# One more 128x128 product on TensorE in each of 24 slots of a four-layer tower on eight cores

## The chip, the cores and the metric

The kernel runs on the 8 cores of one Trainium2 chip, cores 0 to 3 on one die and 4 to 7 on the other. Each core computes its own 8 of 64 images in the later stages. Time is device time in microseconds (us) of the slowest core; several runs are given by their median. TensorE is called PE, VectorE DVE, ScalarE ACT, GpSimd POOL and SyncE SP, as in the profile. PEld is PE's loading of stationary operands.

## The reference, cut to what matters

64 images go through a token stage (a wavelet transform, resized to 64 tokens of 64 features) and then four layers, each a mixer and a mixture of experts, all with residual sums in fp32:

```python
h = tok(x)
h = h + attn_0(layernorm(h));  h = h + moe_0(layernorm(h))   # gated causal scores; routing by image means
h = h + attn_1(layernorm(h));  h = h + moe_1(layernorm(h))   # softmax attention
h = h + attn_2(layernorm(h));  h = h + moe_2(layernorm(h))   # decayed sums over the tokens
h = h + attn_3(layernorm(h));  h = h + moe_3(layernorm(h))   # masked linear attention of 8 heads
```

A mixture scores the experts for each token, keeps the best two, and sums `weight * (gelu(t @ w1[e] + b1[e]) @ w2[e] + b2[e])` over the two (relu in layer 3). Layer 0 routes by the mean over an image's tokens instead, and its softmax takes in a load over all 64 images. No value that the change adds enters any of this.

## The kernel before

The front (to about 160 us) computes tokens, the layer-0 mixer's scores and the image means of all images on every core; a short routing part follows (`pooled_pe` and its fellows), which ends with the weights of layer 0's experts. Behind it each core keeps its own 8 images, in two groups g = 0, 1 of 256 tokens (`MG = 2`, `TJ = 2` tiles of 128 partitions, `GC = 128` columns), and works through four blocks n = 0 to 3.

This last part is a fixed order of 176 slots. A planner, run when the kernel is built, lays three kinds of work into the slots:

- the experts' steps, numbered k = 0 to 87 over (n, g, c). `expert_up` (L1382) multiplies a chunk of the first weights with the group's tokens into one of three PSUM banks (`ZBANKS`, columns 0 to 255), ACT applies the activation (L1411), and two slots later `expert_down` (L1393) multiplies with the second weights; DVE adds the result, weighted, to the sum (L1436);
- the mixers, as threads per block and group (`a0_pe` to `a3_pe` on PE, likewise for the other engines), which step from offset to offset;
- the norms behind a block (`finish_dve`, `finish_pool`).

Every engine runs the slots in order and waits on semaphores; nothing is skipped. In a slot PE runs `expert_up` first, then `expert_down` of the step two slots earlier, then the threads. A mixer's banks come from a ring of three (5 to 7), apart from `ZBANKS`.

What lies in the slots that the change touches: steps k = 13, 14 and 15 (the last of block 0, group 1) go up in slots 20, 21 and 22, and their down products are in slots 22 to 24. No expert goes up again until slots 38 to 41 (k = 16 to 19, block 1, group 0), with down products in slots 40 to 43. Between them lies mixer 1 of the two groups: for g = 0 transposes (L1529) in slot 23, queries' and values' products (L1625, L1631) in 24, scores (L1640) in 25, transposes (L1647) in 27, outputs (L1657) in 28, tokens for the experts (L529) in 35, logits (L1542) in 36; for g = 1 the same in slots 30, 31, 34, 36, 38, 42 and 43. ACT copies or exponentiates between these steps, DVE takes maxima, sums and norms, and POOL computes the norms' reciprocal roots (L419). Mixer 2 follows behind slot 47, with its products L1749 at about 216 us (g = 0) and 226 us (g = 1); block 2's experts begin in slot 81 and mixer 3 with L1886 at about 255 us.

`s_up` counts `expert_up`s, `s_hact` activations and `s_down` `expert_down`s. An `expert_up` of step k >= 3 waits for `s_hact` of k - 2, which frees its bank.

Of the kernel before, what the change touches and what calls it, by code (L numbers as in the profile page):

```python
# [36 lines left out]
def build(nc, a, out):  # L37
    ctx = ExitStack()
    with ctx:
# [3 lines left out]
        def sem(name):  # L43
            return ctx.enter_context(nc.semaphore(name))
# [22 lines left out]
        PS = ctx.enter_context(nc.psum_tensor("PS", [P, 8, 512], F32))  # L67

        w = {}
# [57 lines left out]
        def w1_part(n, low, c, count=1):  # L127
            first = 2 * FIRST_CHUNK[n] + low * NCH[n] + c
            return WSPLIT[:, first:first + count, :].rearrange("p c m -> p (c m)")
# [11 lines left out]
        ZBANKS, YBANKS, IB = (0, 1, 2), (3, 4), 7  # L141
# [104 lines left out]
        STEPS = [(n, g, c) for n, g in BLOCKS for c in range(NCH[n])]  # L246
# [30 lines left out]
        def threads(eng, mixers, finish):  # L277
            drains = eng is not nc.tensor
            out = [Thread(("finish", n, g), finish(eng, m, n, g), drains) for m, (n, g) in enumerate(BLOCKS)] if finish else []
            for n, g in BLOCKS:  # L280
                if mixers[n] is not None:
                    out.append(Thread((n, n, g), mixers[n](eng, g), drains))
            return out
# [53 lines left out]
        s_b1, s_b1a = sem("b1_of_2_projected"), sem("b1_of_2_prepared")  # L337
# [4 lines left out]
        s_up, s_hact, s_down = sem("expert_up"), sem("expert_activated"), sem("expert_down")  # L342
# [171 lines left out]
        def own_base_pe(pe):  # L514
            b = ring.claim(pe, ("base", 0, 0), [(own_base, 1)])
            for g in range(MG):
                for j in range(TJ):
                    ins = nc.tensor.matmul(PS[:, b, block(TJ * g + j, D)], XS[:, g, block(j, P)].bitcast(F32), w["II"][:, :],
                                           start=True, stop=True)
            ins.then_inc(own_turned, 1)  # L520
# [78 lines left out]

        def pooled_pe(pe):
            for q in range(NQ):
                ring.wait_drained(pe, ("xm", 0, q))
            nc.tensor.matmul(PS[0:64, IB, 0:8], MEANS[:, :], w["rw_0"][:, :], start=True, stop=True).then_inc(s_logits, 1)
            own_pe(pe, (NQ - 1,))
            pe.wait_ge(s_probs, 1)
            nc.tensor.matmul(PS[0:64, IB, 0:8], w["ones64"][:, 0:64], RT[0:64, 0, 0, :], start=True, stop=True).then_inc(s_load, 1)

        def spread_images_pe(pe):
            pe.wait_ge(s_imgw, 1)
            nc.tensor.matmul(PS[:, IB, 0:8 * OI], w["ones64"][:, :], IMGW[:, :, :], start=True, stop=True).then_inc(s_wb, 1)
# [750 lines left out]
        def expert_up(pe, k):  # L1364
            n, g, c = STEPS[k]
            if c == 0 and n == 0:
                ring.wait_drained(pe, ("own", 0, 0))
            if c == 0 and n > 0:
                ring.wait_drained(pe, ("tokens", n, g))
            if g == 0 and c == 0:  # L1370
                if n == 3:
                    pe.wait_ge(s_wsplit3, 8)
                    pe.wait_ge(s_last, 16 * len(last))
                else:
                    pe.wait_ge(s_wsplit, (1, 2, 10)[n])
                if n == 0:
                    pe.wait_ge(s_b1a, 1)
                    pe.wait_ge(s_aw, 1)
            if k >= 3:
                pe.wait_ge(s_hact, k - 2)  # L1380
            for low in range(2):
                ins = nc.tensor.matmul(PS[:, ZBANKS[k % 3], 0:2 * GC], w1_part(n, low, c), XS[:, g, :], start=low == 0, stop=low == 1)  # L1382
            ins.then_inc(s_up, 1)

        def expert_down(pe, k):
            n, g, c = STEPS[k]
            pe.wait_ge(s_hact, k + 1)
            if k >= 2:
                pe.wait_ge(s_scaled, TJ * OUTPUTS_BEFORE[k - 1])
            start = n != 2 or c % 2 == 0  # L1390
            stop = n != 2 or c % 2 == 1
            for j in range(TJ):
                ins = nc.tensor.matmul(PS[:, YBANKS[Y_OF[k] % 2], block(j, P)], HB[:, k % 3, block(TI * (j % 2) + j // 2, P)], down_weights(n, c),  # L1393
                                       start=start and j == 0, stop=stop, skip_group_check=True)
            ins.then_inc(s_down, 1)
# [609 lines left out]

        def blocks_pe(pe):
            running = threads(pe, (a0_pe, a1_pe, a2_pe, a3_pe), None)
            for t in range(SLOTS):
                if t == SPREAD_AT:
                    spread_images_pe(pe)  # L2010
                k = STEP_IN.get(t)
                if k is not None:
                    expert_up(pe, k)
                if t == BASE_AT:
                    own_base_pe(pe)
                if t - DOWN_AFTER in STEP_IN:
                    expert_down(pe, STEP_IN[t - DOWN_AFTER])
                for thread in running:
                    thread.run(t)
# [39 lines left out]
        @block_.tensor  # L2059
        def _(pe):  # L2060
            front_pe(pe)
            pooled_pe(pe)
            blocks_pe(pe)
# [160 lines left out]
```

## Time and profile before

| | |
|---|---|
| time, median of 3 runs | 315.26 us (314.6 to 315.54) |
| profiled execution | 314.46 us, span of its slowest core 312.7 us (core 7) |
| spans of the 8 cores | 307.1, 312.5, 309.0, 312.1, 305.5, 311.4, 311.9, 312.7 us |
| mean granted TensorE clock of the 8 cores | 0.875, 0.866, 0.876, 0.882, 0.863, 0.860, 0.861, 0.845 |
| PE busy | 243.2 us, 78% of the span, 2762 products and as many loads |
| DVE, ACT, POOL busy | 198.2, 166.9, 90.0 us |

A granted clock of 1 is 2.4 GHz, 0.5 is 1.2 GHz. The span runs from the first to the last instruction of a core. A busy PE is not PE at its peak: products are pipelined, and the durations of neighbours overlap, so what a product costs in a dense stream is read from start to start. Idle time in front of an instruction is named with the instruction that ended it; where that one had long been done, it was another wait of the same instruction.

### The profile page before, as it was taken

Reading aid. Unit: us, or ns where it says so; the run is one execution under the profiler, and the core shown is the slowest. Engines: PE = TensorE matmul, PEld = TensorE weight load, DVE = VectorE, ACT = ScalarE, POOL = GpSimd, SP = SyncE. Lnnn points to the kernel's source line nnn. Section 1 sums busy time; section 2 is a strip of 40 time slices with the busy share of each in tenths; the row PEclk is TensorE's granted clock in tenths of the full one; section 3 lists DMA queues with packets and bytes.
Section 4 is the critical chain, followed back from the end, with each engine's and each line's share of the span. In section 5 each row is a group of like instructions: output and inputs, shape, how many; then the busy total and the mean of one; then the engine's idle time right before and its main releaser. Section 6 shows DMA issues by size and latency. Waiting matters only on the chain.

```text
span 312.7 us, 7162 instructions; the slowest of 8 cores (305.5 to 312.7 us)
## 1 busy us (share of the span) xinstructions
PE 243.2 (78%) x2762; PEld 178.3 (57%) x2762; DVE 198.2 (63%) x601; ACT 166.9 (53%) x272; POOL 90.0 (29%) x98
## 2 busy tenths in 40 slices
PE   0463876979998978739896995798669899799792
PEld 0120342656766544415596984576449887787692
DVE  0020334649788999996456688696665644766874
ACT  1020112577878999989745564517335554544451
POOL 7000022237578754496020271010122000001010
PEclk9995579788999997995975699555556999999998
DMA  6999999900010287300313000000000000000000
GB/s 155 275 256 234 244 239 217 218 27 2 14 28 6 53 186 224 92 0 2 136 28 110 3 1 0 3 0 0 0 3 0 2 0 3 1 2 0 0 12 8
DMA packets 11537, 21.78 MB, mean 70 GB/s; under 512 B 7264, under 2 KB 8560, under 8 KB 10352
## 3 DMA queue, kind: packets, MB, share of 16 engines
q1 hardware_dynamic: 11504, 21.33, 27.4%
q8 instruction: 22, 0.36, 0.5%
q14 instruction: 11, 0.09, 0.1%
HBM read 19.88 MB, written 0.39 MB: 65 GB/s over the span
## 4 chain that ended last, share of the span: by engine, by line
PE 42%; DVE 27%; issue 11%; ACT 7%; DMA 5%; POOL 4%; SPq 2%; POOLq 0%; DVEq 0%; ACTq 0%
PE PS L1393 10%; DMA IMAGES<-in_x 5%; DVE BIG L1070 5%; PE PS L1382 5%; DVE XT L1070 5%; PE PS L1126 3%; ACT XT L1105 2%; PE PS L877 2%; PE PS L946 2%; PE PS L497 2%; DVE HO L1436 1%; SPq L1338 1%; PE PS L980 1%; DVE XS L546 1%; PE PS L670 1%
## 5 line engine op out<-in xcount | busy, mean ns | idle before, releaser
L1393 PE MATMUL PS<-p_w,BIG 128*128 128x128 f32 x352 | 61.9, 305 | 5.7 <-DVE XO L1436 1.9
L1393 PEld LDWEIGHTS PS<-p_w,BIG 128*128 128x128 f32 x352 | 52.5, 213 | 9.8 <-ACT BIG L1411 8.0
L1411 ACT ACTIVATE BIG<-PS,p_b 128x256 f32<-128x256 f32 x88 | 40.2, 473 | 30.9 <-PE PS L1382 30.0
L1382 PE MATMUL PS<-XS,WSPLIT 128*128 128x256 f32 x176 | 44.0, 351 | 2.1 <-DVE XS L546 2.1
L1105 ACT ACTIVATE BIG<-BIG 128x1408 f32<-128x1408 f32 (+3 forms) x22 | 34.7, 1596 | 6.9 <-DVE BIG L1070 6.6
L1105 ACT ACTIVATE XT<-XT 128x1408 f32<-128x1408 f32 (+3 forms) x22 | 34.5, 1598 | 1.5 <-DVE XT L1070 1.5
L1382 PEld LDWEIGHTS PS<-XS,WSPLIT 128*128 128x128 f32 x176 | 30.0, 221 | 5.2 <-DVE XS L546 2.2
L1070 DVE TENSOR_TENSOR BIG<-p_w,PS 128x1024 f32<-128x1024 f32 (+4 forms) x32 | 32.1, 1042 | 1.0 <-ACT p_w L1015 1.0
L1070 DVE TENSOR_TENSOR XT<-p_w,PS 128x1024 f32<-128x1024 f32 (+4 forms) x29 | 30.0, 1072 | 2.2 <-PE PS L1126 2.2
L877 PE MATMUL PS<-IMAGES,p_rowmap 112*32 112x448 f32 x112 | 17.0, 737 | 17.8 <-DMA IMAGES<-in_x 17.8
L1126 PE MATMUL PS<-XT,p_w 128*32 128x64 f32 (+7 forms) x512 | 22.1, 313 | 6.1 <-ACT XT L1105 3.9
L1070 POOL TENSOR_TENSOR XT<-p_w,WORK 128x640 f32<-128x640 f32 (+3 forms) x15 | 22.4, 1498 | 14.5 <-PE PS L1126 14.5
L1126 PE MATMUL PS<-BIG,p_w 128*32 128x64 f32 (+7 forms) x512 | 21.3, 303 | 6.1 <-ACT BIG L1105 6.1
L396 POOL TENSOR_TENSOR LNS<-LNS,HALFPOW 128x8 f32<-128x8 f32 x5 | 8.7, 1733 | 52.2 <-DVE LNS L387 52.2
L419 POOL TENSOR_TENSOR SMALL<-MV,HALFPOW 128x2 f32<-128x2 f32 x10 | 7.0, 701 | 57.8 <-DVE MV L408 57.6
L1126 PEld LDWEIGHTS PS<-XT,p_w 128*32 128x32 f32 x512 | 12.9, 121 | 13.7 <-ACT XT L1105 8.5
L1070 POOL TENSOR_TENSOR BIG<-p_w,WORK 128x768 f32<-128x768 f32 (+2 forms) x12 | 17.7, 1478 | 9.9 <-PE PS L1126 6.5
L1436 DVE SCALAR_TENSOR_TENSOR HO<-PS,BIG,HO 128x64 f32<-128x64 f32 x64 | 14.3, 277 | 9.7 <-PE PS L1393 9.1
L1126 PEld LDWEIGHTS PS<-BIG,p_w 128*32 128x32 f32 x512 | 12.3, 114 | 12.9 <-ACT BIG L1105 7.8
L877 PEld LDWEIGHTS PS<-IMAGES,p_rowmap 112*32 112x32 f32 x112 | 4.1, 141 | 24.7 <-issue 17.9
L910 DVE COPY BIG<-PS 128x448 f32<-128x448 f32 x4 | 2.5, 624 | 24.5 <-PE PS L877 14.8
L1436 DVE SCALAR_TENSOR_TENSOR XO<-PS,BIG,XO 128x64 f32<-128x64 f32 x64 | 14.9, 277 | 3.9 <-PE PS L1393 3.5
(255 smaller groups left out, 418.8 us busy)
## 6 DMA issues: line engine op xcount, KB each, us to landing
IMAGES<-in_x SPq DMA_DIRECT2D x7, 1568.0 KB, 22.4
p_w<-in_w SPq DMA_DIRECT2D x2, 1024.0 KB, 5.7
XT<-in_x SPq DMA_DIRECT2D x1, 1568.0 KB, 28.8
p_w<-in_w SPq DMA_DIRECT2D x2, 544.0 KB, 5.2
LNB<-XA SPq DMA_DIRECT2D x32, 32.0 KB, 5.2
p_w<-in_w SPq DMA_DIRECT2D x3, 256.0 KB, 3.7
p_w<-in_w SPq DMA_DIRECT2D x1, 512.0 KB, 3.6
p_w<-in_w SPq DMA_DIRECT2D x1, 288.0 KB, 3.6
```

Source lines behind the costliest of these rows:

```text
L396: nc.gpsimd.tensor_tensor(deviation, stat(st, 2, g, n), HALFPOW[:, 0:n], ALU.pow).then_inc(S["rstd"], 1)
L419: nc.gpsimd.tensor_tensor(stat(st, 3, g), MV[:, TJ * g:TJ * g + TJ, 1], HALFPOW[:, 0:TJ], ALU.pow).then_inc(S["rstd"], 1)
L497: ins = nc.tensor.matmul(turned[:, :, s2], XQ[q][:, 2 * s2:2 * s2 + 2, :].rearrange("p s e -> p (s e)"), w["own_of"][:, block(q, 64)], sta ...
L877: ins = nc.tensor.matmul(PS[32 * g:32 * g + 32, b, 0:448], w["rowmap"][:, c, :], images[0:112, 2 * g:2 * g + 2, c, :], start=c == 0, stop= ...
L946: ins = nc.tensor.matmul(PS[32 * r:32 * r + 32, bank, :], ZS[:, q, r, :, :].rearrange("p h i -> p (h i)"), weights, start=True, stop=stop, ...
L1070: return tensor_tensor(gate_half(x, half), u, c, ALU.add)
L1105: nc.scalar.activation(GATE[x % 4][:, 0:n], GATE[x % 4][:, 0:n], ACT.Sigmoid).then_inc(s_gate, 1)
L1126: ins = nc.tensor.matmul(score_half(q, half)[32 * g:32 * g + 32], w["w0"][:, k, :], gate[:, p - first + h, par], start=k == 0 and half == ...
L1382: ins = nc.tensor.matmul(PS[:, ZBANKS[k % 3], 0:2 * GC], w1_part(n, low, c), XS[:, g, :], start=low == 0, stop=low == 1)
L1393: ins = nc.tensor.matmul(PS[:, YBANKS[Y_OF[k] % 2], block(j, P)], HB[:, k % 3, block(TI * (j % 2) + j // 2, P)], down_weights(n, c), start ...
L1411: nc.scalar.activation(HB[:, k % 3, :], PS[:, ZBANKS[k % 3], 0:2 * GC], GELU[n], bias=w[f"b1_{n}"][:, c:c + 1]).then_inc(s_hact, 1)
L1436: nc.vector.scalar_tensor_tensor(out=acc, in0=PS[:, YBANKS[Y_OF[k] % 2], block(2 * j + i, D)], scalar=combine_weights(n, g)[:, j, e:e + 1] ...
```

## The change

In each slot t from 20 to 43, ahead of all other work of PE in that slot, `busy_blocks` waits on `s_hact` and then multiplies the 128x128 identity with itself (fp32) into columns 384 to 511 of the bank that the next `expert_up` will use. These columns are read by nobody. The wait is for the count that this next `expert_up` also waits for; `following` is that step's number. No other engine's program changes.

```diff
--- before.py
+++ after.py
@@ -599,6 +599,20 @@
 
 
 
+
+        BLOCK_BUSY = {20: 1, 21: 1, 22: 1, 23: 1, 24: 1, 25: 1, 26: 1, 27: 1, 28: 1, 29: 1, 30: 1, 31: 1, 32: 1, 33: 1, 34: 1,
+                    35: 1, 36: 1, 37: 1, 38: 1, 39: 1, 40: 1, 41: 1, 42: 1, 43: 1}
+
+        def busy_blocks(pe, t, k):
+            count = BLOCK_BUSY.get(t, 0)
+            if not count or k in (1, 2) or k >= len(STEPS):
+                return
+            if k == 0:
+                pe.wait_ge(s_b1a, 1)
+            else:
+                pe.wait_ge(s_hact, k - 2)
+            for _ in range(count):
+                nc.tensor.matmul(PS[:, ZBANKS[k % 3], 384:512], w["I"][:, :], w["I"][:, :], start=True, stop=True, skip_group_check=True)
 
         def pooled_pe(pe):
             for q in range(NQ):
@@ -2005,12 +2019,15 @@
 
         def blocks_pe(pe):
             running = threads(pe, (a0_pe, a1_pe, a2_pe, a3_pe), None)
+            following = 0
             for t in range(SLOTS):
                 if t == SPREAD_AT:
                     spread_images_pe(pe)
+                busy_blocks(pe, t, following)
                 k = STEP_IN.get(t)
                 if k is not None:
                     expert_up(pe, k)
+                    following = k + 1
                 if t == BASE_AT:
                     own_base_pe(pe)
                 if t - DOWN_AFTER in STEP_IN:
```

## Rows read from the trace of the kernel before

**Rows 1.** The page: its head, and the shares of the chain by engine.

```profile
span 312.7 us, 7162 instructions; the slowest of 8 cores (305.5 to 312.7 us)
...
PE 42%; DVE 27%; issue 11%; ACT 7%; DMA 5%; POOL 4%; SPq 2%; POOLq 0%; DVEq 0%; ACTq 0%
```

**Rows 2.** Stretches of core 7: length, busy us of each engine (instructions), granted clock, DMA.

```profile
190.00:195.00 5.00, 1.53 (x24) 0.81 (x22) 4.25 (x22) 2.53 (x6) 1.40 (x2) 1.00 0.00 0
195.00:212.00 17.00, 14.12 (x74) 11.47 (x75) 13.92 (x75) 6.88 (x20) 2.09 (x3) 0.50 0.01 1
...
236.00:240.00 4.00, 4.00 (x22) 3.80 (x21) 1.82 (x10) 1.57 (x6) 1.94 (x5) 0.57 0.00 0
...
292.00:296.00 4.00, 2.05 (x16) 1.71 (x15) 3.66 (x20) 1.77 (x5) 0.00 (x0) 1.00 0.00 0
```

**Rows 3.** Timeline of core 7, PE, full clock: start, us, instruction, idle before.

```profile
186.02 0.72 PE L1382 MATMUL PS<-XS,WSPLIT 128*128 128x256 f32 x4
...
188.24 0.68 PE L1393 MATMUL PS<-p_w,BIG 128*128 128x128 f32 x4 [0.16 <-ACT BIG L1411]
...
192.15 0.33 PE L1647 MATMUL PS<-p_I,XT 128*128 128x128 f32 x1 [1.53 <-ACT XT L1680]
...
194.23 0.33 PE L1529 MATMUL PS<-p_I,XO 128*128 128x128 f32 x1 [1.05 <-DVE XO L424]
...
242.31 0.60 PE L1393 MATMUL PS<-p_w,BIG 128*128 128x128 f32 x4
242.67 0.48 PE L1382 MATMUL PS<-XS,WSPLIT 128*128 128x256 f32 x2
```

**Rows 4.** Timeline of core 7, PE, half clock.

```profile
198.26 1.02 PE L1542 MATMUL PS<-p_rw,XS 128*128 128x8 f32 x4 [1.00 <-DVE XS L546]
...
236.86 1.05 PE L1393 MATMUL PS<-p_w,BIG 128*128 128x128 f32 x4
237.57 0.77 PE L1382 MATMUL PS<-XS,WSPLIT 128*128 128x256 f32 x2
```

**Rows 5.** The chain that ended last, 212 to 242 us: start, us, what.

```profile
215.94 1.62 PE PS L1749 x4
217.56 0.86 PE PS L1393 x4
218.42 0.72 PE PS L1445 x2
219.14 1.17 PE PS L1393 x4
```

**Rows 6.** Stretches of core 3, columns as in rows 2.

```profile
216.00:220.00 4.00, 3.44 (x14) 2.84 (x14) 2.28 (x11) 3.95 (x5) 0.00 (x0) 0.72 0.00 0
220.00:224.00 4.00, 2.21 (x8) 1.27 (x10) 3.21 (x13) 0.86 (x5) 0.70 (x1) 0.70 0.00 0
```

**Rows 7.** Timeline of core 3, PE: the two groups of L1749.

```profile
215.85 1.62 PE L1749 MATMUL PS<-p_wkrv,XM 128*128 128x192 f32 x4 [0.23 <-POOL XM L1856]
...
225.28 1.62 PE L1749 MATMUL PS<-p_wkrv,XT 128*128 128x192 f32 x4 [0.76 <-POOL XT L1856]
```

**Rows 8.** Timeline of core 5, PE: L1749 and the first L1886.

```profile
214.69 1.62 PE L1749 MATMUL PS<-p_wkrv,XM 128*128 128x192 f32 x4 [0.22 <-POOL XM L1856]
...
224.73 1.62 PE L1749 MATMUL PS<-p_wkrv,XT 128*128 128x192 f32 x4 [0.76 <-POOL XT L1856]
...
253.48 1.71 PE L1886 MATMUL PS<-BIG,p_qh 64*128 64x128 f32 x16 [0.66 <-ACT BIG L1955]
```

**Rows 9.** A stretch of core 4, columns as in rows 2.

```profile
230.00:234.00 4.00, 4.00 (x24) 3.68 (x23) 2.23 (x9) 1.73 (x6) 1.58 (x4) 0.71 0.00 0
```

**Rows 10.** A stretch of core 5, columns as in rows 2.

```profile
234.00:238.00 4.00, 3.91 (x19) 3.77 (x19) 2.44 (x13) 1.78 (x5) 1.94 (x5) 0.51 0.00 0
```

**Rows 11.** Timeline of core 4, PE: second L1749 and first L1886.

```profile
218.57 1.62 PE L1749 MATMUL PS<-p_wkrv,XT 128*128 128x192 f32 x4 [0.75 <-POOL XT L1856]
...
247.58 1.71 PE L1886 MATMUL PS<-BIG,p_qh 64*128 64x128 f32 x16 [0.66 <-ACT BIG L1955]
```

## The prediction

> **What bounds the kernel now.** I read the page's head and its chain first: the slowest core's span is 312.7 us, PE carries 42% of the chain that ended last and DVE 27% [rows 1]. The profiled execution took 314.46 us, so 1.76 us lie outside the span; the median of the three runs, 315.26, is 0.80 above that execution, and I add differences to the median.
>
> Then I cut the slowest core (7) into short stretches, because the added products stand in slots 20 to 43 alone. In time these are about 186 to 207 us. They begin at the last three expert steps of block 0's second group and run over mixer 1 of both groups to the four expert steps of block 1's first group. In 190 to 195 us PE is busy 1.53 of 5 us, at the full clock; over 195 to 212 us the granted clock is 0.50, PE is busy 14.12 us of 17 at that level and DVE 13.92 us [rows 2]. So the clock falls from 2.4 to 1.2 GHz at about 195 us, right behind PE's sparsest stretch, and full clock is back only in 236 to 240 us (0.57 over those 4 us [rows 2]), in the dense expert steps of block 2. The reader is to see two things here. The change is small in PE work, but it stands exactly where PE thins out; and what it costs or brings must be read separately for each side of 195 us.
>
> **The change, part by part.** It removes and moves nothing. It adds 24 products of 128x128 with a wait in front of each.
>
> *The waits.* In slots 20 to 22 the added wait asks for the count that the expert step right behind it asks for itself. From slot 23 on it asks for activations that an expert_down of an earlier slot, ahead on PE, has waited for already. I cost them at nothing: nothing new can hold PE. Bound above: if one did wait, the rows behind it are PE's own steps, and the row with the longest such wait for an activation has 0.16 us [rows 3]. DMA, SP and POOL get no instruction, and no other engine waits for the added products.
>
> *One product.* No row is the identity by itself, but L1393 has the same shape and type, two instructions to a product. Start to start, four of them (two products) take 242.67 - 242.31 = 0.36 us at the full clock [rows 3] and 237.57 - 236.86 = 0.71 us at half [rows 4]. So one added product takes 0.18 or 0.355 us of PE's stream. If all 24 lay on the path this would be 4.3 us or 8.5 us; if all lay in idle time, nothing. Which it is goes by place.
>
> *Slots 20 to 24, full clock.* From the expert_up products at 186.02 on, PE runs up and down products nearly without a break; the only idle row is 0.16 us ahead of the down product at 188.24 [rows 3]. Five products are 0.90 us; that gap, and the wait for the accumulation that stands behind it, may take up 0.3 us of them (my estimate: about twice the gap). DVE's last accumulations of block 0 wait for these products, and DVE's order carries on from there to group 1's norm and to group 0's mixer. I take +0.6 us, between 0.4 and 0.9.
>
> *Slots 25 to 31.* PE stands idle 1.53 us ahead of the transpose at 192.15 and 1.05 us ahead of the one at 194.23 [rows 3]. Seven products are 1.3 us at full clock. They run as soon as they come to the head of the queue, while PE would wait for ACT or DVE, so that idle time is their cover: 0. Without the cover it would be 1.3.
>
> *Slots 32 to 36.* Three products come between the values and the scores of group 1 (L1640), one ahead of the transposes of group 0's tokens, one ahead of its logits (198.26). The last has 1.00 us of idle time to lie in [rows 4]. The other four are 0.7 us at full clock, where the shorter products ahead of them make room, and 1.4 us at half. At half clock the scores come about 1.07 us later; DVE takes them at once, and the token transposes behind them carry this to the logits. So 0 at the full clock, +1.0 at half. The place is within 2 us of the fall, on either side of it, so I take the middle, +0.5.
>
> *Slots 37 to 43.* Seven products, 2.5 us at half clock, lie beside DVE's routing and accumulations, which fill DVE in this stretch (13.92 of 17 us [rows 2]). PE has 17 - 14.12 = 2.9 us of idle time there, and 1.00 of it is spoken for. I take +0.3, between 0 and 1.2.
>
> *What a faster clock gives back.* Behind 195 us the chain holds little of PE until 215.94. There it holds 1.62, 0.86, 0.72 and 1.17 us of products, 4.4 us in all [rows 5]. L1393 at either level goes as 0.36 to 0.71, so full clock would take off about half, at most 2.2 us; I use 1.9. Core 3 has this by itself: its clock stands above half in 216 to 224 us (0.72 and 0.70 of 4 us each, so 1.76 + 1.60 = 3.4 us at the full level [rows 6]). Between its two L1749 groups lie 225.28 - 215.85 = 9.43 us [rows 7], against 224.73 - 214.69 = 10.04 on core 5 [rows 8]. So 3.4 us of full clock gave back 0.61 us there. Earlier, full clock would shorten the logits (1.02 us at half [rows 4]) by some 0.5.
>
> Does the clock stay up? The rows do not settle it. Seven products in 190 to 195 us thicken what PE does, but every wait remains, and there are still breaks. On some cores the fall then comes as before and full clock returns earlier, when slots 37 to 43 fill PE's stream; I expect that return for part of 203 to 215 us, worth -0.3 us, as most of that stretch is DVE's. The Trainium skill speaks against the change here: "TensorE: Matmul & The Clock Gate", section "A second HAM failure mode: psum-queue depth-cycling", says that PE pausing shortly between groups of matmuls, again and again, was enough to make the clock swing between its two levels. The trace agrees so far as the fall at 195 us follows many short waits; by that rule the sum would be that of the slower rival below, by the core-3 row that of the faster one.
>
> *What is halved later.* The rise behind 236 us tells what a delay is worth at the end. Core 4 rises at 230 + 4 - 4 x (0.71 - 0.5)/0.5 = 232.3 us [rows 9], 13.75 us behind its second L1749, core 5 by the same reckoning at 237.9 [rows 10], 13.2 behind its own. From L1749 to the first L1886 core 4 needs 29.01 and core 5 28.75 us [rows 8, 11]. So work that stands 0.55 us further along at the rise saves only 0.26 less: a delay, or a gain, that reaches the dense steps is about halved, as long as the rise stays at its own moment.
>
> *Sum.* 0.6 + 0 + 0.5 + 0.3 - 0.3 = +1.1 us up to block 2, halved: +0.5 us. Forecast 315.26 + 0.5 = 315.8 us, no change that can be told: a measurement of this kernel tells about 0.3%, 0.95 us, from none.
>
> **The rivals.** *Faster: the clock is held.* The added products keep PE at 2.4 GHz from 195 to about 219 us on all the slow cores. Then the toll is 0.6, the way back 0.5 + 1.9 = 2.4, together -1.8 us, and 313.5 us if nothing is halved, 314.4 if it is; I put it at 313.6, since an earlier arrival at the dense steps can also bring the rise forward. For it: in 292 to 296 us PE is busy only 2.05 of 4 us and the clock stays at 1.00 [rows 2], and core 3 shows that such a stretch can rise by itself. Against it: the slowest core sets the time, so one core that falls undoes it, and most of 195 to 212 is DVE's. The Trainium skill, "TensorE: Matmul & The Clock Gate", section "What's actually happening", has the low clock as the default, which activity lifts; by that rule the added products should lift it, as here.
>
> *Slower: the products are paid at half clock.* The fall comes as before and the clock does not return before block 2. The place is 196 to 212 us: 0.6 + 1.0 + 1.2 = 2.8 us. Halved it is +1.4; where it pushes the rise to a later moment, it is all paid and more. I put it at +2.1, 317.4 us. It decides once the delay at the dense steps is over about 1.5 us. For it: PE is busy 14.12 of 17 us in the half-clock stretch [rows 2]. Against it: denser PE is also what precedes every rise.
>
> *Nothing happens.* All products lie in idle time or are undone by the halving, and the clock is as before: 315.3 us.
>
> **How the numbers follow.** The forecast's own case (toll, part of it given back) 0.40, with its own range 315.2 to 316.9; the held clock 0.30; the paid half clock 0.20; nothing 0.10. The first reaches over 316.2 (+0.3%) in about three eighths. So faster 0.30; same 0.25 + 0.10 = 0.35; slower 0.15 + 0.20 = 0.35. The range goes to 313.2, a little beyond the gain not halved, and to 317.5, just over the slower rival, and leaves a tenth out on each side.
>
> **What would show it.** Right: 24 more products (48 matmul instructions); block 0's last down product some 0.6 us later; PE's idle time ahead of the transposes at 192.15 and 194.23 shorter, those waits still there; the clock still down on some cores behind 195 us, but up again for a stretch ahead of 215. Wrong, to the fast side: granted clock 1.00 from 195 to 219 us on cores 7, 1 and 6, and L1749 to L1749 near 9.4 us or less. Wrong, to the slow side: 0.50 throughout 200 to 212 us, logits over 1 us later, and the rise behind 240. What would make the sum wrong most easily is the halving: a rise that jumps to an earlier or a later moment moves the end by a us or more.

## The result, and the profile after

The changed kernel takes 317.71 us (median of 20 runs, 314.79 to 321.33), the one before 315.42 us beside it (20 runs, 313.98 to 318.97). The ratio is 1.0065 with a 95% interval of 1.0039 to 1.0092: slower by 2.05 us, between 1.2 and 2.9. On the prediction's base that is 315.26 x 1.0065 = 317.3 us. Runs in which the cores of one die took over 1% longer at a lower clock, or which lie over 1.5% above the fastest of their kernel, are left out of the ratios and of all means below, for either kernel (six of the 20 of the change).

The profiled execution took 315.89 us. The first lines of its page are the instruction count and the chain's shares by engine.

```profile
span 313.1 us, 7258 instructions; the slowest of 8 cores (305.5 to 313.2 us)
...
PE 40%; DVE 30%; issue 12%; ACT 5%; DMA 5%; POOL 4%; SPq 2%; POOLq 0%; DVEq 0%; ACTq 0%
```

7258 - 7162 = 96 instructions more: 48 matmul instructions, two to a product, and their 48 loads. PE's share of the chain is 40%, where it was 42% [rows 1]. The change is in neither line. It shows when one core is set beside another, for the cores no longer behave alike. Lines beyond 602 have moved by 14: L1529 is now L1543, L1542 L1556, L1749 L1763, L1886 L1900, L1393 L1407, L1411 L1425. The added products are L615.

Four rows of the kernel before that stand in no group above, core 7, PE (start, us, instruction, idle before): a down product of block 0 behind a pause, the last down product of block 0, the second group of L1886, and the last down products of the program.

```profile
184.91 0.68 PE L1393 MATMUL PS<-p_w,BIG 128*128 128x128 f32 x4 [0.70 <-ACT BIG L1411]
...
188.87 0.61 PE L1393 MATMUL PS<-p_w,BIG 128*128 128x128 f32 x4
...
276.99 1.71 PE L1886 MATMUL PS<-BIG,p_qh 64*128 64x128 f32 x16 [0.21 <-ACT BIG L1955]
...
305.20 1.95 PE L1393 MATMUL PS<-p_w,BIG 128*128 128x128 f32 x12
```

The same marks after the change, core 1, whose clock stays up until 206 us:

```profile
183.72 0.68 PE L1407 MATMUL PS<-p_w,BIG 128*128 128x128 f32 x4 [0.70 <-ACT BIG L1425]
...
193.54 0.33 PE L1543 MATMUL PS<-p_I,XO 128*128 128x128 f32 x1 [0.41 <-DVE XO L424]
...
194.82 0.94 PE L615 MATMUL PS<-p_I 128*128 128x128 f32 x6
...
197.57 0.61 PE L1556 MATMUL PS<-p_rw,XS 128*128 128x8 f32 x4 [0.79 <-DVE XS L546]
...
214.87 1.57 PE L1763 MATMUL PS<-p_wkrv,XM 128*128 128x192 f32 x4 [0.23 <-POOL XM L1870]
...
224.22 1.62 PE L1763 MATMUL PS<-p_wkrv,XT 128*128 128x192 f32 x4 [0.75 <-POOL XT L1870]
...
252.80 1.71 PE L1900 MATMUL PS<-BIG,p_qh 64*128 64x128 f32 x16 [0.66 <-ACT BIG L1969]
...
274.94 1.71 PE L1900 MATMUL PS<-BIG,p_qh 64*128 64x128 f32 x16 [0.21 <-ACT BIG L1969]
...
303.15 1.95 PE L1407 MATMUL PS<-p_w,BIG 128*128 128x128 f32 x12
```

Core 3, whose clock is down at 195 us for a short stretch:

```profile
194.86 0.33 PE L1543 MATMUL PS<-p_I,XO 128*128 128x128 f32 x1 [0.41 <-DVE XO L424]
...
196.59 1.65 PE L615 MATMUL PS<-p_I 128*128 128x128 f32 x6
...
200.16 0.61 PE L1556 MATMUL PS<-p_rw,XS 128*128 128x8 f32 x4 [0.75 <-DVE XS L546]
...
217.46 1.62 PE L1763 MATMUL PS<-p_wkrv,XM 128*128 128x192 f32 x4 [0.23 <-POOL XM L1870]
...
226.80 1.62 PE L1763 MATMUL PS<-p_wkrv,XT 128*128 128x192 f32 x4 [0.75 <-POOL XT L1870]
...
255.37 1.71 PE L1900 MATMUL PS<-BIG,p_qh 64*128 64x128 f32 x16 [0.66 <-ACT BIG L1969]
```

And core 4, whose clock is down from 188.8 to 199 us, and down again in block 3:

```profile
188.41 0.33 PE L1543 MATMUL PS<-p_I,XO 128*128 128x128 f32 x1 [0.41 <-DVE XO L424]
...
194.12 1.02 PE L1556 MATMUL PS<-p_rw,XS 128*128 128x8 f32 x4 [0.55 <-DVE XS L546]
...
211.84 1.62 PE L1763 MATMUL PS<-p_wkrv,XM 128*128 128x192 f32 x4 [0.22 <-POOL XM L1870]
...
221.88 1.62 PE L1763 MATMUL PS<-p_wkrv,XT 128*128 128x192 f32 x4 [0.76 <-POOL XT L1870]
...
250.45 1.71 PE L1900 MATMUL PS<-BIG,p_qh 64*128 64x128 f32 x16 [0.66 <-ACT BIG L1969]
...
272.59 1.71 PE L1900 MATMUL PS<-BIG,p_qh 64*128 64x128 f32 x16 [0.21 <-ACT BIG L1969]
...
302.31 1.95 PE L1407 MATMUL PS<-p_w,BIG 128*128 128x128 f32 x12
```

Read as differences from mark to mark, these rows give a table (us; "g1" and "g2" are the first and second group of a line, "transposes" is the second L1543):

| stretch | before | core 1, clock held | core 3, short fall | core 4, long fall |
|---|---|---|---|---|
| transposes to logits L1556 | 4.03 [rows 3, 4] | 4.03 | 5.30 | 5.71 |
| logits to L1763 g1 | 17.68 [rows 4, 5] | 17.30 | 17.30 | 17.72 |
| L1763 g1 to g2 | 10.04 [rows 8] | 9.35 | 9.34 | 10.04 |
| L1763 g2 to L1900 g1 | 28.75 to 29.01 [rows 8, 11] | 28.58 | 28.57 | 28.57 |
| L1900 g2 to the last group of down products | 28.21 | 28.21 | 28.22 | 29.72 |

Ahead of it all stands the toll of slots 20 to 24: from the down product behind the pause to the second transposes 193.54 - 183.72 = 9.82 us, where it was 194.23 - 184.91 = 9.32 [rows 3]. That +0.50 is on every core. Cores 0, 5 and 7 held their clock like core 1 until the logits were done, cores 2 and 6 had core 3's short fall. On all of them it fell once more between 201 and 213 us. Core 5 had no long fall, but did have the late one (31.64 us from L1900 g2 to the end of the last product; core 4 31.66, the other six 30.16 to 30.18).

What the falls are is seen in stretches. First the short fall on core 3 (length, busy us of PE, PEld, DVE, ACT, POOL, granted clock, DMA); a mean of 0.66 over 5 us means 3.4 us at half clock:

```profile
195.00:200.00 5.00, 4.38 (x34) 3.44 (x33) 2.79 (x13) 1.53 (x6) 0.70 (x1) 0.66 0.00 0
```

The long fall and the late fall on core 4, and between them the rise of its clock in block 2:

```profile
190.00:195.00 5.00, 4.45 (x28) 3.70 (x26) 1.99 (x7) 1.19 (x5) 0.34 (x1) 0.50 0.00 0
195.00:200.00 5.00, 5.00 (x33) 4.64 (x34) 4.34 (x25) 3.51 (x8) 0.00 (x0) 0.60 0.00 2
...
232.00:236.00 4.00, 3.76 (x24) 3.07 (x23) 2.46 (x13) 1.73 (x5) 1.95 (x5) 0.85 0.00 0
...
288.00:292.00 4.00, 2.04 (x13) 1.69 (x12) 3.27 (x18) 1.37 (x4) 0.00 (x0) 0.90 0.00 0
292.00:296.00 4.00, 4.00 (x23) 3.60 (x22) 1.80 (x8) 0.73 (x2) 0.00 (x0) 0.67 0.00 0
```

The same of core 1:

```profile
190.00:195.00 5.00, 3.59 (x43) 2.68 (x36) 3.98 (x20) 2.13 (x6) 1.62 (x3) 1.00 0.01 3
195.00:200.00 5.00, 4.21 (x45) 3.63 (x45) 3.47 (x18) 2.31 (x7) 0.47 (x1) 1.00 0.00 0
...
234.00:238.00 4.00, 4.00 (x23) 3.75 (x22) 2.19 (x12) 1.95 (x6) 1.94 (x5) 0.66 0.00 0
...
292.00:296.00 4.00, 3.23 (x24) 2.69 (x24) 3.09 (x15) 1.21 (x3) 0.00 (x0) 1.00 0.00 0
```

In its one profile, no core of the kernel before showed less than full clock in these pauses of block 3; there, 292 to 296 us of core 7 had 1.00 with PE busy 2.05 us [rows 2].

### The profile page after: what moved, and what is told of

Same layout as the page of the kernel before. It is cut to its first block, busy times and chain, and to the rows that moved or that the text cites. A ratio compares the mean times of both kernels' runs of the same rounds, so it can differ in the third digit from the quotient of the medians.

```text
span 313.1 us, 7258 instructions; the slowest of 8 cores (305.5 to 313.2 us)
## 1 busy us (share of the span) xinstructions
PE 239.6 (77%) x2810; PEld 176.9 (57%) x2810; DVE 198.2 (63%) x601; ACT 166.9 (53%) x272; POOL 90.0 (29%) x98
## 4 chain that ended last, share of the span: by engine, by line
PE 40%; DVE 30%; issue 12%; ACT 5%; DMA 5%; POOL 4%; SPq 2%; POOLq 0%; DVEq 0%; ACTq 0%
PE PS L1407 9%; DMA IMAGES<-in_x 5%; DVE BIG L1084 5%; PE PS L1396 4%; DVE XT L1084 4%; PE PS L1140 3%; PE PS L497 2%; ACT XT L1119 2%; DVE HO L1450 2%; PE PS L960 2%; PE PS L891 2%; SPq L1352 1%; PE PS L1154 1%; DVE XS L546 1%; PE PS L684 1%
## 5 line engine op out<-in xcount | busy, mean ns | idle before, releaser
L1407 PE MATMUL PS<-p_w,BIG 128*128 128x128 f32 x352 | 59.4, 296 | 7.4 <-ACT BIG L1425 2.9
L1425 ACT ACTIVATE BIG<-PS,p_b 128x256 f32<-128x256 f32 x88 | 40.3, 473 | 31.9 <-PE PS L1396 30.9
L1407 PEld LDWEIGHTS PS<-p_w,BIG 128*128 128x128 f32 x352 | 50.2, 204 | 11.4 <-ACT BIG L1425 9.0
L1396 PE MATMUL PS<-XS,WSPLIT 128*128 128x256 f32 x176 | 42.3, 336 | 2.1 <-DVE XS L546 2.1
L1396 PEld LDWEIGHTS PS<-XS,WSPLIT 128*128 128x128 f32 x176 | 28.4, 209 | 5.1 <-DVE XS L546 2.2
L1140 PE MATMUL PS<-XT,p_w 128*32 128x32 f32 (+7 forms) x512 | 22.0, 310 | 7.9 <-ACT XT L1119 4.4
L1084 POOL TENSOR_TENSOR XT<-p_w,WORK 128x640 f32<-128x640 f32 (+3 forms) x15 | 22.4, 1500 | 17.5 <-PE PS L1140 17.5
L1140 PEld LDWEIGHTS PS<-XT,p_w 128*32 128x32 f32 x512 | 12.8, 119 | 15.6 <-ACT XT L1119 8.8
```

The costliest lines, as they stand in the source:

```text
L1084: return tensor_tensor(gate_half(x, half), u, c, ALU.add)
L1140: ins = nc.tensor.matmul(score_half(q, half)[32 * g:32 * g + 32], w["w0"][:, k, :], gate[:, p - first + h, par], start=k == 0 and half == ...
L1425: nc.scalar.activation(HB[:, k % 3, :], PS[:, ZBANKS[k % 3], 0:2 * GC], GELU[n], bias=w[f"b1_{n}"][:, c:c + 1]).then_inc(s_hact, 1)
```

## The experiments

Two theories stood at the start, and later runs name a third. **Theory A:** the loss is the second, late fall of the clock in block 3. **Theory B:** the loss is the toll of the added products in slots 32 to 36 when the clock is already down. All experiments change `BLOCK_BUSY` alone (slot: number of products); nobody reads what these products write, so every kernel still computes the reference. In the diffs `dict.fromkeys(range(a, b), n)` stands for n products in each of the slots a to b - 1. Slots 138 to 141 lie in block 3, where the late fall was.

Each result is told as the ratio to the kernel before with its interval. Since every run lists its time and the spans of its eight cores, the difference of the means is also split into the slowest core's span and what the time has beyond that span:

| run | ratio | 95% interval | slowest span, us | beyond the span, us |
|---|---|---|---|---|
| change_again | 1.0120 | 1.0071 to 1.0169 | +2.51 | +0.76 |
| late_cover | 1.0031 | 0.9992 to 1.0070 | +0.78 | +0.25 |
| late_cheap | 1.0035 | 1.0004 to 1.0066 | +0.58 | +0.28 |
| late_only | 0.9986 | 0.9956 to 1.0016 | -0.14 | -0.01 |
| thin_only | 1.0028 | 0.9985 to 1.0071 | +0.58 | 0.00 |
| head_only | 0.9994 | 0.9956 to 1.0033 | -0.23 | -0.02 |
| no_middle | 1.0050 | 1.0024 to 1.0076 | +1.00 | +0.46 |
| no_middle_again | 1.0047 | 1.0011 to 1.0083 | +0.90 | +0.59 |
| thin_twice_late | 1.0007 | 0.9978 to 1.0036 | -0.19 | +0.03 |
| hold_on | 1.0019 | 0.9986 to 1.0052 | +0.17 | +0.38 |
| hold_far | 0.9960 | 0.9929 to 0.9991 | -1.22 | -0.03 |
| hold_all | 0.9970 | 0.9942 to 0.9999 | -1.20 | -0.02 |

A row's last two entries are differences of plain means and need not add up to its ratio exactly. The standard error of a span's entry is 0.3 to 0.6 us (0.7 for change_again, which has few runs); that of an entry in the last column 0.01 to 0.14 (0.21).

**change_again**: the change itself a second time, beside the kernel before on another chip.

```diff
 BLOCK_BUSY = dict.fromkeys(range(20, 44), 1)
```

> The changed kernel itself once more, beside the two others on one chip: 1.004 to 1.009 against before. By both theories its eight cores fall into classes by the clock alone, counted from the twelfth activation of block 0 (122.4 to 123.0 us before) to PE's last down product: about 122.0 to 122.4 us where the clock holds through 195 us, 123.2 where it is back within 4 us, 124.8 where it is away longer, and 1.5 more on a core that falls again behind 290 us; one of the slow classes on at least two cores.

The loss came back, larger. Three cores (2, 4, 5) had both the long and the late fall and needed 121.52 to 121.55 us from the first transposes to the last product, against 117.85 to 118.54 before; core 6 had the late fall alone (119.38), cores 1 and 3 the short one (118.5), cores 0 and 7 none (118.51 and 117.25). Over both profiles of the change, 16 cores, seven held the clock up to the logits, five fell shortly, four fell long, and six, the four long ones among them, had the late fall.

**late_cover**: products where the late fall was, to hold the clock there.

```diff
-BLOCK_BUSY = dict.fromkeys(range(20, 44), 1)
+BLOCK_BUSY = {**dict.fromkeys(range(20, 44), 1), **dict.fromkeys(range(138, 142), 2)}
```

> The change, and two more products of the identity ahead of PE's work in each of slots 138 to 141, where cores 4 and 5 lost the full clock at 291 and 295 us. Theory A (the loss is that second, late fall: it costs 31.65 instead of 30.16 us from the second L1900 of mixer 3 to PE's last down product): no core falls there, that stretch is 30.2 us on all eight, and the time is that of before or up to 1 us less (ratio 0.997 to 1.001). Theory B (the loss is the toll of the added products at half clock between 190 and 200 us, 1.27 to 1.68 us up to the logits, and never comes back): the late stretch doesn't matter and the time stays some 0.6% over before (1.004 to 1.009).

No core fell in block 3. But the eight products cost 0.34 us there on every core (30.50 in place of 30.16 us behind L1900 g2), and cores 1, 2 and 5 had the long fall ahead of the logits (5.71 us). 1.0031 lies between the ranges of the theories, with an interval that reaches into both; the marks say that each holds a part.

**late_cheap**: the same cover at half the products.

```diff
-BLOCK_BUSY = dict.fromkeys(range(20, 44), 1)
+BLOCK_BUSY = {**dict.fromkeys(range(20, 44), 1), 139: 2, 140: 2}
```

> The change, with two more products in slots 139 and 140 alone, where PE waits for DVE anyway (late_cover paid 0.34 us on every core for its eight). Theory A (late fall): no fall behind 285 us on any core, 30.2 us from mixer 3's second L1900 group to the last down product, and about half of the loss against before gone: 1.001 to 1.004. Theory B (the toll paid at half clock around 195 us is the loss): cores whose clock falls there still need 5.3 to 5.7 us from group 1's transposes to the logits and stay 1.5 us late to the end; 1.003 to 1.007. late_cover has already put both at work, with 1.003; what is left open is the split.

Cover without a toll: 30.16 to 30.18 us on all eight cores. Core 2 is the clean case, a long fall as on core 4 above and no late fall (timeline, PE):

```profile
188.19 0.33 PE L1543 MATMUL PS<-p_I,XO 128*128 128x128 f32 x1 [0.41 <-DVE XO L424]
...
193.91 1.02 PE L1556 MATMUL PS<-p_rw,XS 128*128 128x8 f32 x4 [0.55 <-DVE XS L546]
...
272.38 1.71 PE L1900 MATMUL PS<-BIG,p_qh 64*128 64x128 f32 x16 [0.22 <-ACT BIG L1969]
...
300.60 1.95 PE L1407 MATMUL PS<-p_w,BIG 128*128 128x128 f32 x12
```

193.91 - 188.19 = 5.72 us as on core 4, but 300.60 - 272.38 = 28.22, 1.50 less than core 4's 29.72. The loss that is left, 1.0035 with an interval from 1.0004, fits what Theory B names, with the head's toll: on cores 1, 2 and 6 the logits come 1.68 us late, on the other five 1.27.

**late_only**: those four products without the change.

```diff
-BLOCK_BUSY = dict.fromkeys(range(20, 44), 1)
+BLOCK_BUSY = {139: 2, 140: 2}
```

> Two products in each of slots 139 and 140 and nothing else: is the late cover a gain by itself, or only beside the change? Theory A: the kernel before hardly ever falls late, so this is the same as before, 0.998 to 1.002, and the late fall belongs to the change. If the kernel before falls late on some cores too (which its one profile does not show), this is faster, 0.993 to 0.998, and the gain of late_cheap over the change says nothing of the change.

No difference that can be told. So the gain of late_cheap over the change is not one that the kernel before would have had too. The kernel before may still fall late now and then: one of these eight cores, 5, stood where such a fall comes (see *the second fall* in the next section).

**thin_only** and **head_only**: parts of the change.

```diff
-BLOCK_BUSY = dict.fromkeys(range(20, 44), 1)
+BLOCK_BUSY = dict.fromkeys(range(25, 37), 1)
```

> Only slots 25 to 36 keep their product: no toll on block 0's last steps and none on block 1's first. Theory A: the moments at which the clock rises still scatter, so some cores still fall behind 290 us, and the time is over before by 0.2 to 0.8%. Theory B: the toll at half clock is there on the cores whose clock falls at 195 us, the rest is saved, some 0.3 us: 1.002 to 1.007. What tells them apart is core by core: under A every core over 119 us from the first transposes of mixer 1 to PE's last down product has a late fall, under B it has 5.3 us or more from group 1's transposes to the logits.

```diff
-BLOCK_BUSY = dict.fromkeys(range(20, 44), 1)
+BLOCK_BUSY = dict.fromkeys(range(20, 25), 1)
```

> Only slots 20 to 24 keep their product, all at full clock in block 0's last expert steps. The prediction's term for them alone is +0.6 us, halved at the next rise to +0.3. The clock falls at 195 us on all cores as before. Theory A: the rise stays where it was to within 0.3 us, no late fall, ratio 1.000 to 1.002. Theory B says the same of this kernel; a ratio of 1.004 or more would show that the toll of these five, and not the clock, is the loss.

In thin_only the clock is down for slots 32 to 36 on five cores, and the logits come 1.45 us (cores 2 to 5) or 1.68 us (core 7) late; cores 0, 1 and 6 held and lost nothing. Core 7 also had a late fall. In head_only the toll of 0.50 us is there and the logits are on time (4.03 us on all cores); one core, 0, had a late fall, which its profile shows as 31.63 us behind L1900 g2. Neither run can be told from no change by its ratio.

**no_middle**, and the same kernel again: the change without slots 32 to 36.

```diff
-BLOCK_BUSY = dict.fromkeys(range(20, 44), 1)
+BLOCK_BUSY = {**dict.fromkeys(range(20, 32), 1), **dict.fromkeys(range(37, 44), 1)}
```

> The change without the products of slots 32 to 36, which come between the values and the logits in the stretch where the clock falls. Theory B: those five are the whole toll there, so every core needs 4.0 to 4.1 us from group 1's transposes to the logits, whether its clock has fallen or not (5.3 to 5.7 with them), and the time comes within 0.2% of before (0.998 to 1.002). Theory A: cores whose clock falls still fall late too, so some cores keep 31.6 us at the end, and the time stays 0.3 to 0.6% over before.

> One product in each of the slots 20 to 31 and 37 to 43, the five in between left out, a second time: the first time gave 1.0050 [1.0024, 1.0076] with a profile whose cores explain only +0.1 us. Theory A (the late fall of the clock in block 3 makes the loss, and the first profile happened to hold none): in this profile one to three cores need 31.6 us from the second group of L1900 to the last down products instead of 30.2, and the ratio is 1.003 to 1.006. Theory B (the loss lies in slots 37 to 43 at half clock): the logits to the first L1763 take 18.0 to 18.4 us on most cores and the ratio is 1.003 to 1.006 with no late fall. Theory C (the first ratio was scatter of the slowest of eight cores): no late fall, and 0.998 to 1.003.

Core 3 of the first, timeline, PE:

```profile
195.14 0.33 PE L1543 MATMUL PS<-p_I,XO 128*128 128x128 f32 x1 [0.41 <-DVE XO L424]
...
199.17 1.02 PE L1556 MATMUL PS<-p_rw,XS 128*128 128x8 f32 x4 [1.00 <-DVE XS L546]
...
217.49 1.62 PE L1763 MATMUL PS<-p_wkrv,XM 128*128 128x192 f32 x4 [0.23 <-POOL XM L1870]
```

The logits are on time with the clock down (4.03 us, and 1.02 us of half-clock products): so the 1.27 to 1.68 us are the products of slots 32 to 36 at half clock. The price has moved on: logits to L1763 takes 18.32 us here, 17.71 to 18.44 over the 16 cores of both profiles, so slots 37 to 43 cost up to 0.7 us at half clock. None of the 16 cores had a late fall. Their sums, with the 0.28 us that the head adds ahead of the first transposes, are within 0.6 us of the mean before and on average 0.05 us longer; and yet both times were 1.5 us longer. The last column above has 0.46 and 0.59 of that. The rest, 1.00 and 0.90 us in the slowest span (standard errors 0.36 and 0.48), is not in the profiles. Of it, the mean over all eight cores' spans shows only 0.50 and 0.29 us (standard errors 0.23 and 0.29); what remains is that the slowest core stood further from the mean. It stays open.

**thin_twice_late** and **hold_on**: two products in each thin slot, in order to hold the clock.

```diff
-BLOCK_BUSY = dict.fromkeys(range(20, 44), 1)
+BLOCK_BUSY = {**dict.fromkeys(range(25, 32), 2), **dict.fromkeys(range(138, 142), 2)}
```

> Two products in each of slots 25 to 31 (the thin stretch alone), two in each of slots 138 to 141, and none elsewhere. If the clock is held through 195 us on every core, nothing is paid at half clock: 4.03 us from group 1's transposes to the logits on all cores, and no late fall. Theory A: about 0.5 to 1 us faster than before (0.996 to 0.999). Theory B: the clock is held, so the toll is gone too, 0.998 to 1.001. If the clock still falls at 195 us on some cores, those have 5 us or more to the logits.

```diff
-BLOCK_BUSY = dict.fromkeys(range(20, 44), 1)
+BLOCK_BUSY = {**dict.fromkeys(range(25, 32), 2), **dict.fromkeys(range(32, 44), 1)}
```

> Two products in each of slots 25 to 31, one in each of 32 to 43, none in 20 to 24. The doubled ones held the clock through 195 us on all eight cores before; the later ones should carry it on to 205 us or more, without a toll, as nothing is paid at half clock: 4.0 us to the logits, 17.3 from there to mixer 2's first L1763, on all cores. Theory B: 0.5 to 1 us faster than before (0.997 to 0.999). Theory A: the same, unless some cores fall late at 290 to 298 us; then those have 31.6 us at the end and the time is that of before or 0.3% over.

With two products the thin stretch is thin no more. Core 5 of hold_on (columns as in the stretches above):

```profile
190.00:195.00 5.00, 4.91 (x54) 4.09 (x56) 3.53 (x19) 1.50 (x6) 1.39 (x2) 1.00 0.02 3
195.00:200.00 5.00, 3.85 (x40) 3.18 (x40) 3.87 (x23) 2.91 (x8) 0.00 (x0) 1.00 0.00 0
```

PE is busy 4.91 of 5 us, where core 7 had 1.53 before [rows 2]. In thin_twice_late the clock falls 3.7 to 6.7 us behind the second transposes (0.2 to 1.1 before), on seven cores only when the logits have begun. In hold_on it falls at 202.5 to 207.3 us on all eight, the logits are on time in spite of slots 32 to 36 (4.03 us), and the way to L1763 is 17.3 us. Both kernels end about where the one before does. thin_twice_late pays late_cover's 0.34 us in block 3 on every core (30.49 to 30.51 us behind L1900 g2), and on six of its cores the clock then stays down until block 2; on seven cores of hold_on it does so too, and that part takes 10.03 and 28.9 to 29.2 us.

**hold_far** and **hold_all**: products on to slot 80, up to the dense steps of block 2.

```diff
-BLOCK_BUSY = dict.fromkeys(range(20, 44), 1)
+BLOCK_BUSY = {**dict.fromkeys(range(25, 32), 2), **dict.fromkeys(range(32, 45), 1), 51: 1, 52: 2, 53: 1,
+              54: 2, 55: 1, 60: 1, 66: 2, 67: 1, 68: 2, 69: 1, 70: 1, 72: 1, 73: 2, 74: 1, 75: 1, 80: 1, 139: 2, 140: 2}
```

> hold_on, and products in the waits of mixer 2 (slots 44 and 51 to 80, one or two in each of 17 slots), and two in each of slots 139 and 140. If the clock is held from 172 us to the end of PE's work on all cores, PE's products on the path between 216 and 240 us take half the time: some 0.6 us of 10 from L1763 to L1763 and 3 us of 28.9 from there to mixer 3, so 3 to 4 us faster than before (0.987 to 0.991). If the clock falls between 219 and 230 us, where PE has least to do, those products are paid at half clock: 1.000 to 1.006. Both theories ask for the first if the clock holds; the second would bear out theory B.

```diff
-BLOCK_BUSY = {..., 42: 1, 43: 1, 44: 1, 68: 2, ...}
+BLOCK_BUSY = {..., 42: 2, 43: 2, 44: 1, 45: 1, 68: 1, ...}
```

> hold_far with more products just where its clock fell at 203 to 207 us (one more in slots 42, 43 and 45 each; one less in 68). If the clock now holds from 172 us to the end of PE's work on most cores: 17.3 us or less from the logits to L1763 and under 9.4 between the L1763 groups, so 0.6 to 1.2 us below hold_far, 3 us below before (0.988 to 0.993). If it falls at 205 to 210 us all the same, it is hold_far again, 0.995 to 0.998.

Both are faster than the change and, by 0.3 to 0.4% with intervals that end just below 1, faster than the kernel before. That is about a third of what hold_far was expected to gain, for the clock still fell at 202.7 to 207.3 us on its eight cores (204.4 to 214.2 on hold_all's) and came back behind it. The stretch that makes the gain, core 5 of hold_far:

```profile
222.00:236.00 14.00, 10.79 (x79) 8.96 (x77) 9.43 (x45) 6.92 (x20) 4.03 (x12) 1.00 0.00 1
```

and the same stretch of core 5 before:

```profile
222.00:236.00 14.00, 10.36 (x38) 7.90 (x39) 8.91 (x43) 5.55 (x17) 2.28 (x9) 0.50 0.01 2
```

At full clock PE gets through 79 matmul instructions in these 14 us, 27 of them L615's, so 52 of the kernel's own where there were 38. L1763 g2 to L1900 g1 takes 27.2 us on seven cores of hold_far and six of hold_all, 1.7 less than before; the other three fell again at 236.6 to 238.1 us and took 28.75 to 28.77. In both profiles such a core had the longest span. So 1.9 us less on the mean core of hold_far, by the marks, became 1.2 us less on the slowest.

## Why the prediction was right or wrong

The forecast was a small loss, its range held the result, and the direction of its sum was right. That no change could be told was not: the loss is about four times its +0.5. In number the result is that of the slower rival, 317.4 us, but by luck: that rival had the clock down until block 2, and here every core had the full clock for a part of that way, while 1.5 us of a second fall and some 0.7 us outside the spans, which it did not have, went into the loss. Point by point:

*The waits: right.* No added product has idle time from its own wait in the timelines. The bound of 0.16 us was too small, though: ahead of a down product that lies in slots 40 to 43, core 7 waits longer for an activation before the change:

```profile
202.20 1.22 PE L1393 MATMUL PS<-p_w,BIG 128*128 128x128 f32 x4 [0.61 <-ACT BIG L1411]
```

*Price of one product: a little low at full clock, too low at half.* On core 3 the chain that ended last runs through them (start, us, what), at full clock in slot 20 and at half in slots 32 to 34:

```profile
186.40 0.22 PE PS L615 x2
...
195.19 0.32 PE PS L615 x2
...
196.66 1.58 PE PS L615 x6
```

One product is 0.22 us of the chain at full clock, where 0.18 was taken. The three at half clock are 1.58 us, 0.53 each, where 0.355 was taken from the stream of L1393 [rows 4].

*Slots 20 to 24: right.* 0.50 for 0.6. *Slots 25 to 31: right.* The same 0.50 at the second transposes as at block 0's last down product (188.18 - 183.72 = 4.46 us on core 1, 188.87 - 184.91 = 3.96 before), so nothing of them is on the path; PE's idle time ahead of the two transposes shrank from 1.53 and 1.05 us [rows 3] to 0.74 and 0.41 on core 1.

*Slots 32 to 36: the step that was mis-sized.* The prediction had "0 at the full clock, +1.0 at half" and took the middle. Both ends are real: 0 on held cores, 1.27 (short fall) to 1.68 us (long fall) on the others. The middle is no core's number. Nine of 16 cores stood at the upper end, and the time is that of the slowest core, so the upper end should have been the term, and it is 1.27 to 1.68 us instead of 1.0, as a product at half clock costs up to 0.53 instead of 0.355.

*Slots 37 to 43: within its bounds.* Where the clock is up, nothing, since logits to L1763 g1 even got 0.38 us shorter; at half clock up to 0.7, by no_middle.

*What the clock gives back: too low, and on the wrong cores.* Cores 1 and 3 got 0.38 + 0.69 = 1.07 us where -0.3 was forecast; rows 7 and 8 had shown 0.61 of it. But core 4, which needed it most, got nothing. The gain went to cores that had lost least, and a mean over cores does not see that.

*Halving: half right.* The way from L1763 g2 to L1900 g1 is 28.6 us on 13 of the 16 profiled cores of the change (28.72 to 29.12 on the other three), whether the core came 0.6 us early (core 1) or 2.2 us late (core 4). So such a delay gets 0.3 us back and no more, and core 1's early arrival is not cut. By "halved" the +2.2 us of core 4 would have become +1.1; it became +1.9.

*The step that was missing: the second fall.* The stretch 292 to 296 us stood in the prediction as a sign that the clock survives there, and the sum had no term for it. It did so before, at one position of PE's work against the clock. Core 4's and core 1's rows in block 3 hold the same two pauses:

```profile
289.56 0.68 PE L1407 MATMUL PS<-p_w,BIG 128*128 128x128 f32 x4 [1.20 <-DVE XO L1450]
289.99 0.48 PE L1396 MATMUL PS<-XS,WSPLIT 128*128 128x256 f32 x2
291.24 1.19 PE L1407 MATMUL PS<-p_w,BIG 128*128 128x128 f32 x4 [0.77 <-DVE XO L1450]
```

for core 4, and for core 1

```profile
291.89 0.68 PE L1407 MATMUL PS<-p_w,BIG 128*128 128x128 f32 x4 [1.19 <-DVE XO L1450]
292.33 0.48 PE L1396 MATMUL PS<-XS,WSPLIT 128*128 128x256 f32 x2
293.58 0.68 PE L1407 MATMUL PS<-p_w,BIG 128*128 128x128 f32 x4 [0.77 <-DVE XO L1450]
```

Equal work, equal pauses (1.20 and 0.77, 1.19 and 0.77), and only core 4's products double behind them, 1.19 for 0.68. It is worth 1.5 us, with no products of the change within 80 us of it. Four products there take it away (late_cheap).

On which core it comes follows from where the work stands against the clock's rise in block 2. Core 4 rises at 232 + 2 x 4 x (1 - 0.85) = 233.2 us and core 1, by the same reckoning from 234, at 236.7. Core 4 begins L1900 g1 250.45 - 233.2 = 17.25 us behind its rise, core 1 252.80 - 236.7 = 16.1. Over all runs without products in slots 138 to 141 (change, change_again, thin_only, head_only, no_middle twice, hold_on and the kernel before, 64 cores), the eight cores with a late fall stand at 16.9 to 17.3 us, and the 56 without one at 15.1 to 16.1 (15.3 to 15.6 in the kernel before). On all eight the fall came 58.0 us behind the rise. Eight cores with products in slots 139 and 140 stood at 16.9 to 17.5 us as well, and none of them fell. So a core whose work comes 1.3 to 2 us later against the rise than before meets the fall in mixer 3's pauses, and one that comes less than 0.8 us later does not. A core can come to that place otherwise: core 0 of head_only did, and core 5 of late_only, which up to slot 138 is the kernel before, stood at 16.9. Why a core rises early or late against its work was not traced further.

The Trainium skill, "TensorE: Matmul & The Clock Gate", section "A second HAM failure mode: psum-queue depth-cycling", has PE's short pauses between groups make the clock swing; the fall on core 4 agrees, and core 1 with the same pauses and a clock of 1.00 shows that they do not suffice.

*The slowest of eight.* Put the 16 sums of the two profiles (each against the mean sum before, 118.38 us, with 0.28 more ahead of the first transposes) at random on the eight spans of each of 81 runs of the kernel before: the mean core is 1.0 us longer, the slowest 1.8. The same reckoning gives +1.2 for late_cheap, +0.3 for head_only, +0.1 for no_middle and -1.75 for hold_far, against spans of +0.58, -0.23, +1.00 (and +0.90) and -1.22: all but no_middle lie within one and a half standard errors. For the change, 1.8 and the 0.7 of the next point make 2.5 us, against 2.05 (1.2 to 2.9) measured, and 3.3 by the means of change_again. This is a reckoning from 16 profiled cores, not a proof that nothing else is in the loss.

*Beyond the span.* The prediction added 1.76 us for it and let it stand. In 110 runs of the kernel before it is 1.68 to 1.81; in the 20 of the change 1.68 to 3.05, in the middle 2.59. Some 0.7 us of the loss is there (mean 2.41 against 1.75), and no run shows why.

Of the list of what would show it: 48 products, the toll of 0.50, the shorter idle time, and the clock's fall and early return are all as listed for "right", and on seven cores of 16 the clock did not fall near the transposes at all; "logits over 1 us later", from the slow side, is there on cores 2, 3, 4 and 6; the rise behind 240 us never came (231.8 to 239.6).

## What to carry to other kernels

Work added to hold PE's clock is free only where PE would have stood idle: slots 20 to 24 cost 0.50 us at full clock, slots 32 to 36 nothing where the clock was up and up to 1.7 us where it was down. Price it at half clock on the path, for the time is that of the slowest core, and a core that falls pays in full. Shifting a tuned stream by a us or two against the clock's rise can cost another 1.5 us a hundred us later, where a thin stretch meets the clock otherwise: look at every thin stretch on every core, not only at the edited one. When fillers are tried, cover the whole way to the next dense work, and measure each part alone.

## What the runs showed that was not expected

The time beyond the slowest core's span does not follow the number of products. With products in slots 37 to 43 and in none behind them its median is 2.59 us (the change), 2.50 (change_again), 2.02 and 2.37 (no_middle twice) and 1.97 (hold_on). With others behind them it is 1.72 and 1.73 (hold_far, hold_all) or 1.76 and 1.75 with some runs up to 2.79 (late_cover, late_cheap). Without slots 37 to 43 it is 1.73 to 1.75 (thin_only, head_only, late_only, thin_twice_late), as before. No view of the trace shows what fills it, and no run was made to find it: it stays open.

Two products in each of slots 25 to 31, with one in each of the next, held the clock to 202 us or later on all 24 profiled cores of hold_on, hold_far and hold_all; single ones did so on seven of 16. And of 48 profiled cores with products in slots 139 and 140 none had the late fall. Without them six of the change's 16 had it, and two of 48 in the other kernels.
